# Where the weighting of V stands in the two-round steps of an attention kernel

### What is the reference?

```python
qkv = jnp.einsum('bsd,dhf->bshf', x, w_qkv) + b_qkv
q, k, v = jnp.split(qkv, 3, axis=-1)
q = q * cos + _rotate_half(q) * sin
k = k * cos + _rotate_half(k) * sin
...
scores = jnp.einsum('bhqd,bhkd->bhqk', q, k) / jnp.sqrt(jnp.float32(f))
scores = scores + alibi[None]
scores = jnp.where(causal == 0, -1000000000.0, scores)
weights = jax.nn.softmax(scores, axis=-1)
attn = jnp.einsum('bhqk,bhkd->bhqd', weights, v).transpose(0, 2, 1, 3)
...
x = _layernorm(x + attention(x), axis=-1)
x = _layernorm(x + ffn(x), axis=-1)
```

### Which lines change?

The weighing of tile t-1 is no longer divided in the steps of two rounds: `cut` is t in all steps. TensorE's order in such a step was scores (first round), half of the weighing, transposes of head 0, scores (second round), the other half, transposes of head 1, turned output. It is now scores, all of the weighing, transposes of head 0, scores, transposes of head 1, turned output. The second `weigh` gets an empty range and issues nothing. The orders of ScalarE, VectorE, GpSimd and the queues stay as they are.

```diff
                     ahead = score_rounds(t + 2)
-                    cut = (t + 1) // 2 if ahead == 2 else t
+                    cut = t
                     if ahead:
                         score_round(n, t + 2, 0)
                     if t:
                         weigh(n, u, t - 1, range(0, cut))
                     turn(n, t, 0)
                     if ahead == 2:
                         score_round(n, t + 2, 1)
                         weigh(n, u, t - 1, range(cut, t))
                     turn(n, t, 1)
```

### What does the profiler show before the change?

How to read it: one execution, slowest core, us unless ns; L and a number is a source line. 1 busy time by engine, 2 the same in 40 slices (tenths; PEclk the granted TensorE clock), 3 DMA queues, 4 the chain that set the end, 5 groups by cost and what they waited for, 6 DMA issues and landing times. The chain is left out here.

```text
span 2842.8 us, 56977 instructions
## 1 busy us (share of the span) xinstructions
PE 2673.4 (94%) x22502; PEld 2195.7 (77%) x22502; DVE 1679.0 (59%) x4617; ACT 1407.8 (50%) x2633; POOL 756.7 (27%) x769
## 2 busy tenths in 40 slices
PE   5999589999999999999999999999799999999998
PEld 4888467777777777777787777777678888888887
DVE  6888466676676677667667667667341531632623
ACT  2000256666666666666656666666243243343432
POOL 3666504404413423422431441440000000000000
PEclk9999799999999999999999999999899999999999
DMA  4677422122112112212202202201344534545444
GB/s 136 202 215 207 132 87 72 46 72 80 55 55 83 68 39 83 75 32 84 78 28 83 80 27 90 72 27 46 142 148 148 178 141 142 181 145 184 142 148 149
DMA packets 145361, 298.72 MB, mean 105 GB/s; under 512 B 20036, under 2 KB 62788, under 8 KB 138952
## 3 DMA queue, kind: packets, MB, share of 16 engines
q1 hardware_dynamic: 127816, 261.84, 26.8%
q10 hardware_dynamic: 17280, 33.20, 3.8%
HBM read 198.50 MB, written 96.47 MB: 104 GB/s over the span
## 5 line engine op out<-in xcount | busy, mean ns | idle before, releaser
L626 ACT ACTIVATE rows<-rows,row_min 128x256 f32<-128x256 f32 (+14 forms) x480 | 600.3, 1254 | 11.2 <-DVE row_min L680 11.2
L634 ACT ACTIVATE pt<-ps_t 128x512 f32<-128x512 f32 (+3 forms) x800 | 401.1, 536 | 383.1 <-PE ps_t L776 380.3
L796 PE MATMUL ps_v<-pt,v 128*64 128x128 f32 x8704 | 562.3, 278 | 18.8 <-DVE o_nat L707 13.1
L776 PE MATMUL ps_t<-ident,rows 128*128 128x128 f32 x4320 | 571.2, 280 | 2.8
L796 PEld LDWEIGHTS ps_v<-pt,v 128*64 128x64 f32 x8704 | 470.3, 137 | 121.6 <-issue 76.5
L776 PEld LDWEIGHTS ps_t<-ident,rows 128*128 128x128 f32 x4320 | 465.7, 141 | 86.6 <-issue 63.8
L680 DVE CUSTOM_DVE_ANT_0 rows<-ps_s,bias,row_min 128x512 f32<-128x512 f32 (+3 forms) x768 | 462.4, 647 | 45.4 <-PE ps_s L754 45.4
L694 DVE COPY pt<-ps_t 128x512 f32<-128x512 f32 (+2 forms) x480 | 280.2, 601 | 326.2 <-PE ps_t L776 322.7
L680 DVE CUSTOM_DVE_ANT_0 rows<-ps_s,bias 128x512 f32<-128x512 f32 (+2 forms) x480 | 299.3, 661 | 119.6 <-PE ps_s L754 117.4
L754 PE MATMUL ps_s<-k_hi,q_hi 64*128 64x512 f32 (+2 forms) x1280 | 277.6, 429 | 55.4 <-POOL k_lo L587 30.1
L576 POOL TENSOR_SCALAR bias<-rel,slopes 128x512 f32<-128x512 f16 (+1 forms) x160 | 208.1, 1311 | 409.2 <-DVE lo_max L714 390.3
(11 more groups left out here) (110 smaller groups left out, 4022.5 us busy)
## 6 DMA issues: line engine op xcount, KB each, us to landing
slab_hi<-slab_scratch SPq DMA_DIRECT2D x100, 512.0 KB, 3.6
slab_lo<-slab_scratch SPq DMA_DIRECT2D x100, 512.0 KB, 4.5
qk_scratch<-turned_qk SPq DMA_DIRECT2D x256, 64.0 KB, 2.2
qk_scratch<-turned_qk ACTq DMA_DIRECT2D x256, 64.0 KB, 2.4
v_scratch<-v_rows SPq DMA_DIRECT2D x16, 1024.0 KB, 4.6
q_raw<-qk_scratch SPq DMA_DIRECT2D x16, 1024.0 KB, 5.4
k_raw<-qk_scratch SPq DMA_DIRECT2D x16, 1024.0 KB, 7.4
v<-v_scratch SPq DMA_DIRECT2D x16, 1024.0 KB, 10.5
```

What stands on the lines that cost most here:

```text
L626: act.activation(r, r, ACT.Exp, bias=row_min[:, t, head, last:last + 1], scale=-1.0, accum_out=row_sum[:, t, head:head + 1]).then_inc(expe ...
L634: act.activation(pt[:, t % 2, head, k0:k0 + k, :], ps_t[:, bank(e), 0:k * P].rearrange("p (k c) -> p k c", k=k), ACT.Copy).then_inc(out_by ...
L776: last = pe.transpose(ps_t[:, bank(e), j * P:(j + 1) * P], rows_of(t)[:, head, (k0 + j) * P:(k0 + j + 1) * P], ident[:])
L796: last = pe.matmul(ps_v[d, t % 2, :], v[:, u, k, d], pt[:, t % 2, head, k, :], start=k == 0, stop=k == t)
```

### What were the times without the change?

| | |
|---|---|
| median of three runs | 2851.07 us (2848.21 to 2866.95) |
| the profiled execution | 2844.64 us, span 2842.8 us |
| TensorE matmuls busy | 2673.4 us, 94% |
| VectorE busy | 1679.0 us, 59% |
| ScalarE busy | 1407.8 us, 50% |
| GpSimd busy | 756.7 us, 27% |
| weighing (L796), TensorE | 562.3 us in 8704 instructions |
| transposes of the rows (L776), TensorE | 571.2 us in 4320 instructions |
| copies out of the ring by ScalarE (L634) | 401.1 us in 800 |

### What was expected?

The prediction took TensorE to bound attention, with no slack elsewhere to recover new waits. Eight steps times 16 pairs at 0.6 us gave 77 us; it put 2851 + 75 at about 2926 us, range 2885 to 2955.

### Did it help?

Slower: a run takes 1.3% more time than it did.

The changed kernel takes 2892.14 us (median of 4 runs, 2891.41 to 2895.82). Against the kernel before (2856.24 us, the median of its four runs by then) the ratio is 1.0126, with a 95% interval of 1.0087 to 1.0165. In the runs made later beside the experiments the kernel before had a median of 2850.02 us (35 runs, 2842.54 to 2864.29), so the loss is 36 to 42 us. Of the ten runs of each of two experiments, two ran at a lower granted clock (0.84 or less, where the others have 0.98) and took 3045 us or more, and the medians given here leave them out. The profiled executions are 51 us apart (2895.82 and 2844.64 us). Attention holds 44 of them: its last turned output starts at 2055.26 us, where it started at 2011.55.

The account below looks back on a forecast made before the run.

Parts of the forecast that it names:

- TensorE bounds attention: Attention, step 9: TensorE bounds the time, its matmuls busy 7.57 of 7.60 us; it would newly wait for copies.
- all but 0.2 us a step would be absorbed: Two-round steps: copies and exponentials close up, under 0.2 us a step remains, 2865 us or below; within 1% had chance 0.10.
- The wait of step 9: Step 9: ScalarE is done 2.9 us after second-round scores begin, TensorE needs 2.2, so it waits about 0.7 us.
- moving work earlier gains nothing in the first round: First round of a step in attention: no wait is there to be removed, so earlier weighing gains nothing.
- The mean of 0.6 us a step: Eight two-round steps: 0.2 to 0.9 us lost in each, 0.6 in the mean, 77 us over 128 steps.
- step 12: Step 12: ScalarE alone gives back about 0.5 us of wait; VectorE's bias adds before its block copy make it about 0.8.
- ScalarE sets the wait in the early steps and VectorE in the late ones: Step 9: wait of 0.7 us for ScalarE's last copy; step 12: VectorE raises ScalarE's 0.5 us to about 0.8.

### Why was the prediction right in direction and too large?

The main cause of the loss is that TensorE's last instruction of a two-round step, the transpose of the output, now waits for the copies of ScalarE and VectorE, which the second half of the weighing used to cover. Those waits went from 7.2 to 67.5 us. With that transpose issued one step later, behind the next scores, and the weighing still undivided, the kernel took 2835.42 us in place of 2892.14, while the same move with the weighing divided took 2846.68 us against 2850.02 without it.

**That TensorE bounds attention and waits follow from uncovered copies: right.** The forecast was about 75 us more, 2926 us, in a range of 2885 to 2955. Measured were 2892 us, 36 to 42 us more: in the range, near its lower end, and about half of the forecast size. That all but 0.2 us a step would be absorbed, with a time of 2865 us or below, did not happen.

**The wait of step 9, forecast 0.7 us: the term was too large.** It measured 0.49 us. The forecast added the rows of ScalarE's exponential, the read of its sum, the output copy and the block copy end to end, 2.9 us from the start of the second-round scores (the rows add up to 2.98). They took 2.65 us (1031.55 to 1034.20), because back-to-back instructions overlap in their rows: the next instruction began 1.37 us into the exponential's row of 1.47, 0.09 us into the 0.20 of the read and 0.16 us into the 0.28 of the copy. The Trainium skill, in "Perfetto Trace Analysis", section "DVE / Act Engine Instruction", says that the reported span of such an instruction runs until its writes are acknowledged, while the next one may start its reads before that; by that rule rows of one engine overlap, and this trace agrees, with 0.16 beside 0.28 us.

**That moving work earlier gains nothing in the first round: wrong, in two places.** First, a weighing in one run is shorter than in two. In step 9 of one pair it held TensorE for 1.24 + 1.02 = 2.26 us in two runs (1011.34 to 1012.58 and 1014.72 to 1015.74) and for 2.12 us in one (1028.19 to 1030.31), and in the mean of the pairs it was 0.15 us shorter in each of the steps 8 to 13. Between the two kernels with the late output transpose, five steps that wait for nothing differ by 0.14 to 0.17 us each. Over the eight steps and 16 pairs the weighing held TensorE for 20.2 us less, where the forecast had nothing that gives time back. So step 9 grew by 0.31 us, not 0.7. Second, step 6 did have a wait to be removed. In the kernel before, its second-round scores waited for VectorE in 14 of the 15 pairs looked at, 17.5 us in all. VectorE was late at its product into `o_nat` (L707):

```profile
DVE o_nat L707 <- issue: 45.9, 15, 9.2
```

No other engine's work ended these 15 waits. By the code the product of tile 4 also waits for the store of tile 0 out of the same buffer, and in 15 of the 16 pairs it began 0.08 us after that store had landed. The store landed 9.0 to 11.9 us after its issue in these pairs, behind the loads of the next pair on the same queue; in the last pair, which has no such loads ahead of it, it took 2.9 us, and the product did not wait. With all of the weighing ahead of the second-round scores their wait fell to 13.2 us, and step 6 became shorter (7.15 to 6.78 us), where the forecast had every step at least 0.2 us longer.

**The mean of 0.6 us a step: wrong by the steps that it was spread over.** The forecast read two steps closely and gave the rest similar terms. For step 12 it had ScalarE give back 0.5 us (its rows make 1.46 - 0.84 = 0.62) and VectorE raise that to 0.8; measured were 0.91 us. Steps 7 and 13 grew by 0.81 and 0.82 us, in the forecast's 0.2 to 0.9. Steps 10 and 11 came out 0.06 and 0.10 us shorter. There the turned output takes the bank of a block that ScalarE copies, as in step 9, but the second-round scores have two units and last 1.25 us where they last 0.89 in step 9, and head 1's transposes last 1.35 and 1.46 us in place of 1.24, so ScalarE's chain is covered all the same (0.02 us of idle time or less). With the weighing undivided in steps 6, 10 and 11 alone the kernel took 2843.41 us, ratio 0.9978 (0.9963 to 0.9994), a small gain, where 0.2 us or more a step would have been a loss of about 10 us or more. The mean of all eight steps is 2.81 / 8 = 0.35 us; 128 x 0.35 = 45 us, which is attention's growth in the profiles.

**The forecast that ScalarE sets the wait in the early steps and VectorE in the late ones: right.** Taking the output copy out of ScalarE's chain shortened steps 8 and 9 by 0.19 and 0.17 us and left steps 12 and 13 where they were.

The budget of attention in the profiles, then, counted from the start of one run of TensorE to the start of the next: +65 us in head 1's transposes up to the output transpose, -20 us from weighing in one run, -5 us in step 6, where head 0's transposes and the scores behind them are 0.32 us shorter, and +5 us at the first-round scores of steps 7 and 12, whose cause is not shown; together +45 us, as measured. The list of waits has 60 of the 65 us: in step 9, head 1's transposes are shown busy for 1.31 us ahead of the wait, and held TensorE for 1.24 us where nothing behind them waited.

### What carries over to other kernels?

On an engine that never waits, independent work between two dependent groups is not idle filler: it is the cover for the other engines' chain. Before such work is moved, add up for each step what those engines must do between the last input they get and the first result that is needed, and compare it with what is left; steps of one loop can differ in sign. When the cover must go elsewhere, look at which instruction waits: here one 0.33 us transpose, whose result nobody needed soon, held everything behind it, and issuing it behind the next scores turned a 1.3% loss into a gain of 0.5%.

### What did the runs show of the hardware?

TensorE paid about 0.15 us for each additional run of the same small matmuls between other kinds of work, with no wait in the list: 2.26 us in two runs, 2.12 us in one, 0.15 us in each of the steps 8 to 13 in the mean of 15 pairs, and 0.14 to 0.17 us in five steps between two other kernels. What in the change of kind costs this is not shown. The busy time is no measure of it. The weighing's went from 562.3 to 532.6 us, by 30 us, with the same 8704 instructions and means of 278 and 276 ns, where the weighing held TensorE for 20.2 us less: the row of a run lasts 0.07 us beyond the start of the next kind (1.31 us for 1.24, and 2.19 for 2.12), and this tail is counted once less with each run that is gone. TensorE's total fell by 2.7 us only: by 8.4 in attention, where tails ahead of a wait now count as busy, while it rose by 6.9 us behind attention, in code that is the same. The Trainium skill, in "Perfetto Trace Analysis", section "Identifying the Most-Contended Engine", says that the busy share of matmuls is no good measure of how near TensorE is to its limit; the trace agrees, with 30 us beside 20. Times between starts are what could be compared here.
